# Two heads in one instruction, block products without weights, and one decay table in the backward solve of a gated delta rule

## The edit

On VectorE one instruction now covers both heads inside a block. The update of a block's rows by a solved row, which was one fused multiply-add for each head and row, becomes one plain product over all open rows of both heads, and one addition. The solved rows stay in PSUM, where the block's past rows and the weighed sums read them. Beta and the norm of the key leave the value step: they are multiplied into the negated keys, and the result is scaled after the sums (`scales`). The step table and the past table become one (`FADE_AT`). On GpSimd the value and the decay of the rows below are issued without a wait between them, the decay goes ahead of the product, the small table of in-block keys (`KI0`) and the weighted mask (`W30`) are no longer made, the logarithms of a block need one first instruction instead of two, and the late rows get one more product at the end of a pair. `...` marks what is left out.

```diff
-                        last = tt(ar(ST0 + STEP_AT[b], (STEP_AT[-1], 2), (w, n - 1), (1, w)), ar(M0 + MASK_AT[b] + w, (0, 2), (w, n - 1), (1, w)),
-                                  grid(gg, H * TP, 2 * c * TP + a + 1, (TP, 2), (1, n - 1), (0, w)), ALU.mult)
+                    pool.wait_ge(solve_step, steps_to(c - 1, True) if part else steps_to(c))
+                mine = [(b, a, n, 2 * (ROWS - a)) for b, (a, n) in enumerate(BLOCKS) if (b < UPPER) == bool(part)]
+
+                def row(b, k, m=1):
+                    w = 2 * (ROWS - BLOCKS[b][0])
+                    return ar(FA0 + FADE_AT[b] + k * w, (FADE_AT[-1], 2), *([(w, m)] if m > 1 else []), (1, w))
+
+                for b, a, n, w in mine:
+                    m = n if a else n - 1
+                    last = tt(row(b, 0, m), ar(M0 + MASK_AT[b] + (n - 1) * w, (0, 2), (-w, m), (1, w)),
+                              grid(gg, H * TP, 2 * c * TP + a + n - 1, (TP, 2), (-1, m), (0, w)), ALU.mult)
                 link(last)
                 for k in range(1, 4):
-                    for b, (a, n) in enumerate(BLOCKS):
-                        if a and (b < UPPER) == bool(part):
-                            w = 2 * (ROWS - a)
-                            x = [ar(PA0 + PAST_AT[b] + i * w, (PAST_AT[-1], 2), (1, w)) for i in (k - 1, k)]
-                            last = tt(x[1], x[1], x[0], ALU.add)
+                    for b, a, n, w in mine:
+                        if a:
+                            last = tt(row(b, n - 1 + k), row(b, n - 2 + k), row(b, n - 1 - k), ALU.add)
                     if k < 3:
                         link(last)
                 last.then_inc(sums_made, 1)
...
                     tt(ar(KK0[c % 2] + 32 * r, (992, 2), (32, n), (1, m)), ar(KQS0 + 64 * r + 1, (2048, 2), (64, n), (1, m)),
                        grid(minus, 2 * T, r, (T, 2), (1, n), (0, m)), ALU.mult).then_inc(kk_made, 1)
-                pool.wait_ge(kk_made, 3 * c + 2)
-                pool.wait_ge(fade_made, 1)
-                for r, n, d in ((1, 3, 3), (4, 25, 4)):
-                    last = tt(ar(KI0[c % 2] + 4 * r, (4 * T, 2), (4, n), (1, d)), ar(KK0[c % 2] + 33 * r - 1, (992, 2), (33, n), (-1, d)),
-                              grid(fade, H * TP, 2 * c * TP + r, (TP, 2), (1, n), (0, d)), ALU.mult)
-                last.then_inc(kk_made, 1)
 
...
                 for r in range(T - 1, -1, -1):
-                    v = ar(G30 + 2 * LATE * r, (1, 2 * LATE))
-                    link(tt(v, v, ar(W30 + 2 * LATE * r, (1, 2 * LATE)), ALU.mult))
+                    v = ar(G30 + 2 * LATE * r, (LATE, 2), (1, LATE))
+                    valued = done(tt(v, v, ar(M30 + LATE * r, (0, 2), (1, LATE)), ALU.mult))
                     if r == 0:
+                        pool.wait_ge(pool_step, valued)
                         break
                     below = ar(G30, (2 * LATE, r), (1, 2 * LATE))
+                    done(tt(below, below, ar(D30[c % 2] + 2 * LATE * r, (0, r), (1, 2 * LATE)), ALU.mult))
+                    pool.wait_ge(pool_step, valued)
                     link(tt(ar(P30, (2 * LATE, r), (LATE, 2), (1, LATE)), ar(G30 + 2 * LATE * r, (0, r), (LATE, 2), (1, LATE)),
                             ar(KK0[c % 2] + 32 * r, (1, r), (992, 2), (0, LATE)), ALU.mult))
                     link(tt(below, below, ar(P30, (2 * LATE, r), (1, 2 * LATE)), ALU.add))
-                    link(tt(below, below, ar(D30[c % 2] + 2 * LATE * r, (0, r), (1, 2 * LATE)), ALU.mult))
                     if c and r == 28:
                         logs(c, 0)
                     if c and r == (20, 14, 20)[c - 1]:
...
+                x = xx(ROWS, (1024, 2), (32, T), (1, T - ROWS))
+                link(tt(x, ar(P30, (LATE, 2), (2 * LATE, T), (2, T - ROWS)), ar(P30 + 1, (LATE, 2), (2 * LATE, T), (2, T - ROWS)), ALU.add))
+                tt(x, x, grid(bk, 4 * T, 2 * T * (c % 2), (T, 2), (1, T), (0, T - ROWS)), ALU.mult).then_inc(x3_done, 1)
                 pool.wait_ge(x3_done, c + 1)
 
             def gate(c, half):
...
+                    def now(r, *dims):
+                        return ps(3 * S + (r - a) * w, (half, 2), *dims, (1, w))
+
+                    def faded(k, *dims):
+                        return ar(FA0 + FADE_AT[b] + k * w, (FADE_AT[-1], 2), *dims, (1, w))
+
+                    def value(r):
+                        return done(tt(now(r), now(r), ar(M0 + MASK_AT[b] + (r - a) * w, (0, 2), (1, w)), ALU.mult))
+
+                    def decay(r):
+                        x = now(a, (w, r - a))
+                        return done(tt(x, x, faded(n - 1 - (r - a), (0, r - a)), ALU.mult))
+
+                    past = 0
+                    after(max(ended))
+                    loaded = done(nc.vector.tensor_copy(now(a, (w, n)), ar(GA0 + (2 * ROWS + 2) * a, (GA, 2), (2 * ROWS, n), (1, w))))
+                    if a:
+                        whole = done(nc.vector.tensor_copy(ps(3 * S + 384, (48, 2), (1, w)), faded(2 * n - 2)))
+                    after(loaded)
+                    valued = value(top)
+                    decay(top)
                     for r in range(top, a, -1):
-                        for s in range(r - 1, a - 1, -1):
-                            for hh in range(2):
-                                if s == r - 1:
-                                    dve.wait_ge(head_step[hh], ready[hh])
-                                k0 = KI0[c % 2] + 4 * T * hh + 4 * r + r - 1 - s
-                                done(hh, stt(now(hh, s), col(hh, r), arena[:, k0:k0 + 1], now(hh, s), ALU.mult, ALU.add))
-                                if s == r - 1:
-                                    nearest[hh] = steps_of[hh]
-                        for hh in range(2):
-                            dve.wait_ge(head_step[hh], nearest[hh])
-                            value(hh, r - 1)
+                        m = r - a
+                        after(valued)
+                        made = done(tt(ar(PB0, (168, 2), (w, m), (1, w)), now(r, (0, m)), ar(KK0[c % 2] + 32 * r + a, (992, 2), (1, m), (0, w)), ALU.mult))
+                        if b and r == top:
+                            after(summed_of)
+                            total = sums(b - 1)
+                        if b and r == top - 1:
+                            after(total)
+                            scales(b - 1)
+                        after(made)
+                        x = now(a, (w, m))
+                        added = done(tt(x, x, ar(PB0, (168, 2), (w, m), (1, w)), ALU.add))
+                        if a and r == a + 1:
+                            past = done(tt(ps(2 * S, (144, 2), (w, n - 1), (1, w)), now(r, (w, n - 1)), faded(n - 1, (w, n - 1)), ALU.mult))
+                        after(added)
+                        valued = value(r - 1)
                         if r - 1 > a:
-                            for hh in range(2):
-                                dve.wait_ge(head_step[hh], steps_of[hh] - 1)
-                                decay(hh, r - 1)
-                        ready = list(steps_of)
-                        if b and r == top:
-                            for hh in range(2):
-                                dve.wait_ge(head_step[hh], entered[hh])
-                                weighed_block(hh, b - 1)
-                            weighed_at = list(steps_of)
-                        if b and r == top - 1:
-                            for hh in range(2):
-                                dve.wait_ge(head_step[hh], weighed_at[hh])
-                                sum_block(hh, b - 1)
+                            decay(r - 1)
...
-                            done(hh, tt(col(hh, 0, a), col(hh, 0, a), ps(3 * S + 384 + 48 * hh, (0, a), (1, w)), ALU.mult))
+                        after(whole)
+                        x = ar(GA0 + 2 * a, (GA, 2), (2 * ROWS, a), (1, w))
+                        spread = done(tt(x, x, ps(3 * S + 384, (48, 2), (0, a), (1, w)), ALU.mult))
+                        ended, made = [spread] * 2, [0, 0]
                         for k in range(n - 1, -1, -1):
                             for hh in range(2):
-                                after(hh)
-                                done(hh, tt(ps(S * hh, (w, a), (1, w)), ps(2 * S + 192 * hh + k * w, (0, a), (1, w)),
-                                            key(hh, a + k, (1, a), (0, w)), ALU.mult))
+                                after(max(past if k else valued, ended[hh] if k < n - 1 else 0))
+                                made[hh] = done(tt(ps(S * hh, (w, a), (1, w)),
+                                                   ps(2 * S + 144 * hh + (k - 1) * w, (0, a), (1, w)) if k else ps(3 * S + half * hh, (0, a), (1, w)),
+                                                   key(hh, a + k, 0, a), ALU.mult))
                             for hh in range(2):
-                                after(hh)
-                                done(hh, tt(col(hh, 0, a), col(hh, 0, a), ps(S * hh, (w, a), (1, w)), ALU.add))
```

(139 more changed lines are left out.)

33 lines of the change are left out of this document (7 added, 26 removed).

## The program it belongs to

```python
scores = softmax(h @ Wgate); rw, sel = top_k(scores, 2); rw = rw / sum(rw)
w_full = zeros.at[bi, li, sel].set(rw);  m = w_full > 0
q, k = l2norm(silu(h @ Wq)), l2norm(silu(h @ Wk));  v = silu(h @ Wv)
beta = sigmoid(h @ Wb);  g = -exp(A_log) * softplus(h @ Wa + dt_bias)
beta_e = beta * m;  g_e = where(m, g, 0)
def step(S, (qt, kt, vt, bt, gt)):
    S = S * exp(gt)
    kv = einsum('bhk,ebhkv->ebhv', kt, S)
    delta = (vt - kv) * bt
    S = S + kt * delta
    return S, einsum('bhk,ebhkv->ebhv', qt * scale, S)
o = scan(step, 0, xs);  core = einsum('ble,eblhv->blhv', w_full, o)
core = rmsnorm(core) * o_norm_weight * silu(h @ Wg);  out = h + core @ Wo
```

## Baseline

| what | value |
|---|---|
| median of 3 runs | 606.87 us (605.43 to 607.81) |
| profiled execution | 604.7 us, span 603.2 us |
| granted TensorE clock | mean 0.803 |
| busy share of the span | PE 69%, weight load 50%, DVE 82%, ACT 47%, POOL 63% |
| DVE and POOL busy, 310 to 360 us | 45.85 and 43.89 of 50 us |
| DVE and POOL busy, 360 to 410 us | 46.37 and 44.92 of 50 us |
| DVE and POOL busy, 545 to 603 us | 28.60 and 0 of 58 us |

### Profiler output for the unedited kernel

How to read it: one execution, slowest core, us unless ns; L and a number is a source line. 1 busy time by engine, 2 the same in 40 slices (tenths; PEclk the granted TensorE clock), 3 DMA queues, 4 the chain that set the end, 5 groups by cost and what they waited for, 6 DMA issues and landing times. The chain is left out here.

```text
span 603.2 us, 14797 instructions
## 1 busy us (share of the span) xinstructions
PE 414.5 (69%) x5688; PEld 298.8 (50%) x5688; DVE 496.5 (82%) x1853; ACT 283.9 (47%) x511; POOL 379.5 (63%) x712
## 2 busy tenths in 40 slices
PE   4897395598939889415068998644489625398657
PEld 3775274475716666113026974532466323375527
DVE  4987749437589999979999969899997799999153
ACT  5234533587566656505145648351725442315170
POOL 1663003310469888889898989889898989881000
PEclk9999567598769878857568999677879766889588
DMA  8500000000002481152001000720000000000003
GB/s 194 150 1 1 2 0 1 0 1 3 3 0 73 112 171 39 35 96 47 1 2 37 36 2 2 165 50 1 2 1 1 2 2 2 1 1 1 4 0 136
DMA packets 35414, 20.72 MB, mean 34 GB/s; under 512 B 25616, under 2 KB 31120, under 8 KB 35216
## 3 DMA queue, kind: packets, MB, share of 16 engines
q1 hardware_dynamic: 35344, 19.78, 13.6%
HBM read 11.45 MB, written 8.32 MB: 33 GB/s over the span
## 5 line engine op out<-in xcount | busy, mean ns | idle before, releaser
L1472 DVE TENSOR_TENSOR psum<-psum,arena 128x192 f32<-128x192 f32 (+2 forms) x192 | 81.2, 469 | 0.0
L523 PE MATMUL psum<-hnT,keep 128*128 128x512 f32 x128 | 68.4, 684 | 18.3 <-ACT kqs L755 15.9
L1476 DVE TENSOR_TENSOR arena<-arena,psum 128x192 f32<-128x192 f32 (+2 forms) x192 | 79.5, 454 | 0.0
L1023 POOL TENSOR_TENSOR arena<-arena 128x360 f32<-128x360 f32 (+14 forms) x120 | 70.8, 590 | 9.4
L1022 POOL TENSOR_TENSOR arena<-arena 128x360 f32<-128x360 f32 (+14 forms) x120 | 69.8, 582 | 9.4
L1020 POOL TENSOR_TENSOR arena<-arena 128x360 f32<-128x360 f32 (+14 forms) x120 | 66.7, 556 | 9.4
L620 PEld LDWEIGHTS psum<-keep,gbuf 128*128 128x128 f32 x248 | 58.4, 310 | 16.5 <-issue 7.8
L582 PE MATMUL psum<-sq,keep 128*128 128x512 f32 x48 | 34.5, 885 | 42.4 <-DVE gbuf L1498 42.4
L1436 DVE SCALAR_TENSOR_TENSOR psum<-arena,psum 128x8 f32<-128x8 f32 (+6 forms) x336 | 60.5, 246 | 0.0
L620 PE MATMUL psum<-keep,gbuf 128*128 128x128 f32 x248 | 56.2, 379 | 5.1 <-DVE gbuf L1527 5.1
L523 PEld LDWEIGHTS psum<-hnT,keep 128*128 128x128 f32 x128 | 26.6, 217 | 53.4 <-ACT kqs L755 24.7
(11 more groups left out here) (230 smaller groups left out, 1047.1 us busy)
## 6 DMA issues: line engine op xcount, KB each, us to landing
scratch<-s SPq DMA_DIRECT2D x24, 256.0 KB, 2.8
arena<-scratch SPq DMA_DIRECT2D x24, 256.0 KB, 5.3
arena<-in_xT_dram SPq DMA_DIRECT2D x3, 672.0 KB
out_dram<-h SPq DMA_DIRECT2D x7, 256.0 KB, 2.0
keep<-in_late_dram SPq DMA_DIRECT2D x1, 1453.5 KB, 6.8
arena<-in_early_dram SPq DMA_DIRECT2D x1, 896.0 KB, 4.9
arena<-in_xT_dram SPq DMA_DIRECT2D x1, 588.0 KB
out_dram<-h SPq DMA_DIRECT2D x1, 192.0 KB, 1.9
```

The costliest lines, as they stand in the source:

```text
L523: mm(psum[:, o, :], wproj[1 - w][:, c * 128:(c + 1) * 128], hnT[:, b:b + 4].rearrange("p b j t -> p (b j t)"), start=True, stop=True).then ...
L1023: link(tt(below, below, ar(D30[c % 2] + 2 * LATE * r, (0, r), (1, 2 * LATE)), ALU.mult))
L1472: done(hh, tt(ps(S * hh, (w, a), (1, w)), ps(2 * S + 192 * hh + k * w, (0, a), (1, w)), key(hh, a + k, (1, a), (0, w)), ALU.mult))
L1476: done(hh, tt(col(hh, 0, a), col(hh, 0, a), ps(S * hh, (w, a), (1, w)), ALU.add))
```

## Timing with the edit

Run time went down by 5.6%.

| | before | after |
|---|---|---|
| median | 606.15 us (604.97 to 607.81, 4 runs) | 572.31 us (568.79 to 576.27, 4 runs) |
| profiled execution, span | 603.2 us | 567.2 us |
| DVE busy | 496.5 us, 1853 instructions | 447.9 us, 1361 instructions |
| POOL busy | 379.5 us | 352.0 us |

The ratio of after to before is 0.944, with a 95% interval of 0.937 to 0.951: faster by 33.8 us.

A forecast was written before the change was run, and what follows sets the result against it. VectorE and GpSimd were taken to bound the solve together, with GpSimd setting the end after the change. Savings of 33, 5 and 10 us make 48, less 4 held back: 606.9 minus 44 is 563 us, between 550 and 580.

The forecast's parts named there:

- GpSimd's chain sets the pace: In the solve, VectorE's larger saving was expected to leave GpSimd setting the end.
- GpSimd's sum: GpSimd's savings: 33 us from pauses and work left out, after about 2 us for an added product, plus 5 us overlap.
- the pauses of 0.08 us: On GpSimd, two of four pauses between dependent instructions of each of 120 rows go: twice 9.4 us, 19 us.
- 5 us for overlap: On GpSimd, instructions without a wait should also overlap by a little, estimated at 5 us.
- 4 us back: Held back from the 48 us gain for new waits on TensorE's and ScalarE's work of the pair before.
- VectorE's 100 us: VectorE's blocks: fewer small instructions save 25 us per pair, 100 us in all, less perhaps 15 us for dependent waits.
- 38 small instructions: VectorE's count per block before, against 20 after; each was taken to have about 160 ns of fixed cost.
- The way to the other side: Strongest counter-case: two-head VectorE instructions run at half rate with full drains, about 612 us; slower was given 0.03.
- the last turn starts when GpSimd is done: In the last pair, the turn no longer lags GpSimd, giving the 10 us by which GpSimd was early.
- what follows the turn stays: After the last turn, the remaining work was claimed to be unchanged; no size was given.

The follow-up runs named there:

- the stand-in: Five unread products of 372 elements per pair on GpSimd, with its four waits per late row restored, in the changed kernel keeping VectorE's part: 606.35 us, ratio 1.001.

## Review

### Why the prediction was right in the time and where its steps missed

The time was forecast as 563 us, between 550 and 580, and came out at 572.3.

**Main cause.** GpSimd's chain of instructions paced the solve, and it became shorter; VectorE's shorter solve is what let the program follow. The two engines that solve a pair meet at its end. GpSimd's chain of the four pairs lost 44.3 us in the profile and VectorE's busy time 48.6 us (496.5 to 447.9), and the program lost 33.8 us. VectorE's part gave nothing alone: with it and GpSimd's work as long as before the kernel took 606.35 us against 605.93 us before. With GpSimd's two waits less per row and the old VectorE part it took 595.97 us; GpSimd's whole part on the old VectorE part was not run. With the whole change but those two waits put back it took 588.11 us: on top of the rest of the change, the two waits are worth 16 us of the 34. From 606.35 to 588.11 us, 18 us, came with the work that GpSimd no longer does, less up to some 5 us by which the stand-in for that work was too long.

**Right: GpSimd's chain sets the pace, and VectorE's surplus is lost in waits.** Before, VectorE waited 11.6 us for GpSimd at three turns. With VectorE's part alone it waited 38.7 us at the four turns.

**GpSimd's sum, 38 us, was near but for two parts.** It counted the pauses of 0.08 us, twice 9.4 us, and 5 us for overlap; a removed wait is worth 0.12 us (the next start comes 0.17 instead of 0.30 us after that of the value), twice in 120 rows 29 us, not 24. With the work left out the chain lost 44.3 us. Against that stood 7.4 us of a new wait in the third pair. The forecast kept 4 us back for all such waits. The chain as a whole came 37 us earlier, where the forecast had 34 (38 less 4): near, for two errors that offset each other.

**Wrong: VectorE's 100 us.** Its solve was estimated to lose 25 us per pair, less some 4 for dependences; in the last pair it lost 13.9 us from turn to turn, 1.8 us of it a shorter wait for ScalarE's copies of the scores (4.14 to 2.33 us), and in the whole program its busy time fell by 48.6 us for 492 instructions less, 0.10 us for each. The step that failed took the mean duration of an instruction, less its elements, as its price, about 160 ns. (That figure fits the product of 144 elements; the fused update's 226 ns for 8 elements would have given some 220. And 18 instructions less in each of seven blocks make 20 us per pair at 160 ns, not 25.) Six fused updates of 56 elements, 269 ns each by the mean duration, take 1.18 us together in the kernel before:
```profile
548.21 1.18 DVE L1436 SCALAR_TENSOR_TENSOR psum<-arena,psum 128x56 f32<-128x56 f32 x6
549.31 0.45 DVE L1411 SCALAR_TENSOR_TENSOR arena<-psum,bk,arena 128x56 f32<-128x56 f32 x2
```
From 548.21 to 549.31 that is 0.183 us for each. The rest of the duration, 0.09 us, overlaps the next instruction, which belongs to the other head and waits for nothing. So 38 small instructions in a block were cheaper than they looked, and the 20 that replace them cost more than a count of them says, as several now wait for their direct predecessor: in the kernel after, a decay starts 0.20 us after the value (507.31 to 507.51), and the weighed product that waits for the value 0.31 us after it:
```profile
507.31 0.28 DVE L1420 TENSOR_TENSOR psum<-psum,arena 128x112 f32<-128x112 f32 x1
507.51 0.51 DVE L1424 TENSOR_TENSOR psum<-psum,arena 128x336 f32<-128x336 f32 x1
...
511.80 0.28 DVE L1420 TENSOR_TENSOR psum<-psum,arena 128x112 f32<-128x112 f32 x1
512.11 0.62 DVE L1490 TENSOR_TENSOR arena<-psum,weigh 128x448 f32<-128x448 f32 x1
```
The plain products over the rows above a block go by the same rule: two of 192 elements take 0.53 us from start to start, 0.265 us each, while their mean duration is 357 ns.
```profile
240.28 0.62 DVE L1463 TENSOR_TENSOR psum<-psum,arena 128x192 f32<-128x192 f32 x2
240.81 0.61 DVE L1468 TENSOR_TENSOR arena<-arena,psum 128x192 f32<-128x192 f32 x2
```
The Trainium skill, Vector Engine (DVE) Microarchitecture Reference, section 5.2, gives 1.04 ns per column plus about 75 ns per instruction after overlap for one- and two-source instructions. By that 1.04 ns, as an estimate, the plain products here cost 65 ns over their elements, which is near it, while the fused update costs 125 ns. The Trainium skill, Perfetto Trace Analysis, section Optimizing Scalar/DVE Operations, says that an instruction's fixed overhead shows in the profiled latency at about twice its size, since half of it overlaps the next instruction. The trace agrees in kind: over the elements, by the same estimate, it is 211 ns by the mean duration against 125 ns from start to start for the fused update, and 157 ns against 65 ns for the plain product.

Splitting every two-head instruction into one for each head made the kernel only 4.8 us slower (576.75 us) with 548 more VectorE instructions. So most of VectorE's gain isn't from putting two heads in one instruction: in the last pair 2.6 us of the 13.9. That it comes from the plain products in place of fused ones and from fewer of them is what is left of the change; no run took that part alone.

**The way to the other side, that two-head instructions run at half rate, did not come.** A two-head product of 192 elements takes 356 ns, a one-head product of the same size 357 ns. The 612 us given for it was not worked out from any row.

**Wrong: the last turn starts when GpSimd is done.** Ten microseconds were counted for this. Since VectorE gained half of what was forecast, it finished last in the fourth pair: GpSimd's late sums were done at 508.59 us and the transpose began at 513.86. GpSimd's last sums came 37.0 us earlier, and the turn's lag behind them shrank only from 10.1 to 6.4 us. So 3.7 of the 10 us came, and the turn came 40.7 us earlier, not 48.

**Missing: TensorE.** The forecast said that what follows the turn stays. But the last core products also wait for the projection and gates of the pair before, and those for GpSimd's second gate, on which TensorE waits 9.83 us in the last pair. Before, that chain ended at 556.00 us, 2.2 us ahead of the transposed weights. Now it ends at 521.38 us, 3.8 us behind them. The products started 4.5 us after the transpose, so the span lost 36.0 us instead of 40.7. In the profile, then, 37 and 3.7 us less 4.6 us for the later start of the products make the 36, where the forecast had 34 and 10. With the second gate of two pairs moved three late rows forward, and nothing else changed, the kernel took 565.34 us, 6.6 us less than the changed kernel measured beside it (571.97 us); TensorE waited 3.92 us for the gate, and the products started 0.05 us after the transpose ended (517.94 to 517.99).

**Open.** In the third pair VectorE waits 8.70 us for the core products of the pair before, and GpSimd 7.37 us for VectorE. These products started 21.9 us after the transposed weights were ready (342.03 to 363.93 us), 16.5 us in the kernel before (364.84 to 381.29). An earlier second gate did not help there. TensorE is busy 47.39 of 50 us from 310 to 360 us, which points to its own work as the limit; no run shortened that work. Nor is it explained why the changed kernel's times lie further apart (568.79 to 576.27 us) than those before (604.97 to 607.81 us); with the earlier gate they lie between 563.64 and 566.15 us.

### What to carry to other kernels

Where two engines meet at the end of each stage, work out both chains, and the third one that feeds on what they release on the way. The chain that ends last sets the gain, not the sum of the savings: here 44 us on GpSimd and 49 us on VectorE gave 34 us of time. Price a small instruction by the distance from its start to the next start, never by its mean duration, and separately for one that waits for its predecessor and one that does not. After a large gain on the solve, move forward what another engine needs from inside it: one gate, moved by three rows in two of the pairs, gave a further 6.6 us.

### What the runs showed of the hardware

- On GpSimd a wait for the instruction directly ahead costs 0.12 us (a start 0.08 us after its end instead of 0.04 us before it): 0.30 us from the start of a 12-element product to the next start with the wait, 0.17 us without.
- On VectorE a fused multiply-add of 56 elements takes 0.183 us from start to start where nothing waits, and a plain product of 192 elements 0.265 us. An instruction that waits for its direct predecessor starts 0.11 us later than one that doesn't (0.31 against 0.20 us behind the same instruction of 112 elements).
- Instructions whose patterns cover both heads run at the rate of the plain ones. The in-block decay over both heads with 192 elements:
```profile
L1424 DVE TENSOR_TENSOR psum<-psum,arena 128x192 f32<-128x192 f32 x8 | 2.8, 356 | 0.0
```
  Its mean of 356 ns is that of the one-head product of the same size (357 ns).
